# Inverse deviations as exp of -0.5 ln on ScalarE, with the table sets loaded by hand

### Which function is being tuned?

```python
def _layernorm(x, axis=-1, eps=1e-05):
    m = jnp.mean(x, axis=axis, keepdims=True)
    v = jnp.var(x, axis=axis, keepdims=True)
    return (x - m) / jnp.sqrt(v + eps)
...
def _gat_head(x, src, dst, Wh, asrc, adst):
    h = x @ Wh
    s_src = h @ asrc
    s_dst = h @ adst
    e = jax.nn.leaky_relu(s_src[src] + s_dst[dst], negative_slope=ALPHA)
    m = jax.ops.segment_max(e, dst, num_segments=N)
    ex = jnp.exp(e - m[dst])
    denom = jax.ops.segment_sum(ex, dst, num_segments=N)
    attn = ex / denom[dst]
    out = jax.ops.segment_sum(attn[:, None] * h[src], dst, num_segments=N)
    return jax.nn.elu(out)
...
x = _layernorm(x + _L0_gnn_ref(x, src, dst, ...), axis=-1)
x = _layernorm(x + _L1_gnn_ref(x, edge_index, ...), axis=-1)
x = _layernorm(x + _L2_gnn_ref(x, edge_index, ...), axis=-1)
x = _layernorm(x + _L3_gnn_ref(x, node_vec, edge_weight, edge_attr_42, ..., edge_index), axis=-1)
```

### What was edited?

In the third layer's rows ScalarE computes ln(variance + eps) where it took the root, and one step later exp(-0.5 times that), which is the inverse deviation; VectorE's reciprocal is left out. The dense groups whose root would come at or after the exponential of the third layer's weights do the same. The table sets are loaded by hand: the root's at the start, the one with logarithm and exponential ahead of the weights' exponential, the root's again behind it in the first layer, and the root's at the start of the last stage.

```diff
--- before.py
+++ after.py
@@ -418,6 +418,11 @@
                          {"x3": 6, "x3T": 2, "hT": 2, "h": 3, "y4": 3, "sq4": 1, "o": 3},
                          {"ss4": 2, "sd4": 2, "r4": 2}, ("p_x3T p_h", "p_hT p_y4"), {"h": "H", "o": "out"})
         self.biased = mem.sem("d_y4_biased")
+        self.logs_from = self.SLOTS
+
+    def by_logarithm(self, g):
+
+        return 4 * g + 20 >= self.logs_from
 
     def sp(self, sp, s):
         if (g := self.group(s, 0)) is not None:
@@ -447,8 +452,18 @@
             self.transposes("p_x3T", "x3", g)
 
     def act(self, act, s):
+        if (g := self.group(s, 21)) is not None and self.by_logarithm(g):
+            self.made(act, "sd4", g)
+            self.made(act, "r4", g, 1)
+            self.left(act, "r4", "o", g)
+            act.activation(self.buf("r4", g)[:, :], self.buf("sd4", g)[:, :], ACT.Exp, scale=-0.5).then_inc(self.S["r4"], 1)
         if (g := self.group(s, 20)) is not None:
-            self.root(act, "sd4", "ss4", "r4", g, "eps", 1.0 / F)
+            if self.by_logarithm(g):
+                self.made(act, "ss4", g)
+                self.left(act, "sd4", "r4", g)
+                act.activation(self.buf("sd4", g)[:, :], self.buf("ss4", g)[:, :], ACT.Ln, bias=self.W["eps"][:, :], scale=1.0 / F).then_inc(self.S["sd4"], 1)
+            else:
+                self.root(act, "sd4", "ss4", "r4", g, "eps", 1.0 / F)
         if (g := self.group(s, 18)) is not None:
             self.square(act, "sq4", "y4", "ss4", g)
         if (g := self.group(s, 15)) is not None:
@@ -461,7 +476,7 @@
             self.read_out(act, "x3T", "p_x3T", "p_hT", g)
 
     def dve(self, dve, s):
-        if (g := self.group(s, 21)) is not None:
+        if (g := self.group(s, 21)) is not None and not self.by_logarithm(g):
             self.inverse(dve, "r4", "sd4", "o", g)
         if (g := self.group(s, 19)) is not None:
             self.total(dve, "ss4", "sq4", ("sd4",), g)
@@ -603,6 +618,7 @@
             @block.scalar
             def _(act):
                 until = on(lambda i: beside.dense.act(act, i))
+                act.preload_act_table_set("sqrt_and_others")
                 act.wait_ge(s["attr_zeroed"], 1)
                 whole = E // F
                 edges = io["edge_attr_42"][:, EMB:EMB + RELATIONS]
@@ -914,12 +930,15 @@
         got_d.stages += 1
 
 
-def weights_of_edges(nc, io, W, D, beside, count, scale):
+def weights_of_edges(nc, io, W, D, beside, count, scale, logs_after=False):
 
 
     P = BLOCK * HEADS
     STEPS = 25
+    EXPONENTIAL = 23
     places = beside.take(STEPS, count)
+    if logs_after:
+        beside.dense.logs_from = places[EXPONENTIAL].start
     with Phase(nc) as m:
         top, keys = m.sb("top", [P, BLOCKS, F]), m.sb("keys", [P, BLOCKS, F])
         fresh = m.sb("fresh", [P, BLOCKS * F + 1])
@@ -1052,9 +1071,12 @@
             @block.scalar
             def _(act):
                 until = on(lambda i: beside.dense.act(act, i))
-                until(23)
+                until(EXPONENTIAL)
+                act.preload_act_table_set("natural_log_exp_and_others")
                 act.wait_ge(s["shifted"], 2)
                 act.activation(D["scores"][:, :, :], D["scores"][:, :, :], ACT.Exp, scale=scale).then_inc(s["weights_ready"], 1)
+                if not logs_after:
+                    act.preload_act_table_set("sqrt_and_others")
                 until(STEPS)
 
 
@@ -1181,6 +1203,23 @@
             wait(act, s["inverse_dev_full"], j)
             self.nc.scalar.activation(self.dev[:, :], self.kept[j % 2][:, :, 1:2].rearrange("p t a -> p (t a)"), ACT.Sqrt,
                                       bias=self.W["eps"][:, :]).then_inc(s["dev_full"], 1)
+
+    def logarithm(self, act, t):
+        s = self.s
+        if ends_pass(t):
+            j = t // UNROLL
+            act.wait_ge(s["moments_kept"], j + 1)
+            wait(act, s["inverse_dev_full"], j)
+            self.nc.scalar.activation(self.dev[:, :], self.kept[j % 2][:, :, 1:2].rearrange("p t a -> p (t a)"), ACT.Ln,
+                                      bias=self.W["eps"][:, :]).then_inc(s["dev_full"], 1)
+
+    def exponential(self, act, t):
+        s = self.s
+        if ends_pass(t):
+            j = t // UNROLL
+            act.wait_ge(s["dev_full"], j + 1)
+            wait(act, s["normal_full"], UNROLL * j)
+            self.nc.scalar.activation(self.inverse[:, :], self.dev[:, :], ACT.Exp, scale=-0.5).then_inc(s["inverse_dev_full"], 1)
 
     def rows_of(self, dve, out, y, t):
         s, u = self.s, t % UNROLL
@@ -1761,7 +1800,9 @@
                         wait(act, s["root_multiplied"], t - 1)
                         act.copy(x3T[v][:, :], p_T[v][:, 0:F]).then_inc(s["x3T_full"], 1)
                     if (t := at(k, 13)) is not None:
-                        norm.deviation(act, t)
+                        norm.logarithm(act, t)
+                    if (t := at(k, 14)) is not None:
+                        norm.exponential(act, t)
                 over_all_tiles(step, places, lambda i: beside.dense.act(act, i))
 
             @block.vector
@@ -1771,7 +1812,6 @@
                         norm.keep(dve, t)
                     if (t := at(k, 17)) is not None:
                         y = plane(D["Y"], t, 0, F)
-                        norm.invert(dve, t)
                         norm.rows_of(dve, y, y, t)
                     if (t := at(k, 6)) is not None and ends_pass(t):
                         j, a, b = pass_of(t)
@@ -1948,6 +1988,8 @@
 
             @block.scalar
             def _(act):
+                if not hidden:
+                    act.preload_act_table_set("sqrt_and_others")
                 for k in range(STEPS):
                     if hidden and (t := at(k, 5)) is not None:
                         v = t % 2
@@ -2068,7 +2110,7 @@
             hidden_rows(nc, io, W, D, beside)
             output_rows(nc, io, W, D, beside)
             gat_messages(nc, io, W, D, beside)
-            weights_of_edges(nc, io, W, D, beside, 24, 1.0)
+            weights_of_edges(nc, io, W, D, beside, 24, 1.0, logs_after=True)
             gat_rows(nc, io, W, D, beside)
         weights = Memory(nc, stack)
         w_rel1, D["w_rel2c"] = weights.sb("w_rel1", [F, RELATIONS, F]), weights.sb("w_rel2c", [F, RELATIONS, F])
```

### Where does the old version spend its time?

How to read it: one execution, slowest core, us unless ns; L and a number is a source line. 1 busy time by engine, 2 the same in 40 slices (tenths; PEclk the granted TensorE clock), 3 DMA queues, 4 the chain that set the end, 5 groups by cost and what they waited for, 6 DMA issues and landing times. The chain is left out here.

```text
span 2352.0 us, 50423 instructions
## 1 busy us (share of the span) xinstructions
PE 2027.5 (86%) x12267; PEld 1577.1 (67%) x12267; DVE 1857.5 (79%) x6252; ACT 1516.9 (64%) x4936; POOL 1332.7 (57%) x1631
## 2 busy tenths in 40 slices
PE   4999999999677759997888996577779999799995
PEld 4887888888555549995666995456546666455553
DVE  4777999999679858886775776588868888698885
ACT  2778777777578857775666884577734444355553
POOL 2555888886233345545875771322156656478886
PEclk9999999999889969999999998999889999899997
DMA  6776888877544445656775554344343333222221
GB/s 133 226 236 219 268 263 265 263 260 241 161 136 145 144 134 176 186 165 197 245 235 175 187 188 133 112 138 156 131 124 88 85 87 88 66 57 63 66 66 37
DMA packets 289328, 372.96 MB, mean 159 GB/s; under 512 B 58598, under 2 KB 142321, under 8 KB 289044
## 3 DMA queue, kind: packets, MB, share of 16 engines
q1 hardware_dynamic: 251426, 319.08, 42.7%
q0 software_dynamic: 25088, 50.17, 7.5%
q10 hardware_dynamic: 12530, 0.50, 0.4%
HBM read 165.12 MB, written 205.75 MB: 158 GB/s over the span
## 5 line engine op out<-in xcount | busy, mean ns | idle before, releaser
L2004 DVE SCALAR_TENSOR_TENSOR phase_added<-phase_p_w,relation,phase_added 128x128 f32<-128x128 f32 x1176 | 337.9, 344 | 10.5 <-PE phase_p_w L1918 7.8
L1918 PE MATMUL phase_p_w<-w_rel,phase_rowsT 128*128 128x512 f32 (+1 forms) x588 | 254.2, 525 | 0.4 <-ACT phase_rowsT L1970 0.4
L482 POOL TENSOR_TENSOR phase_o<-phase_y,phase_r 128x512 f32<-128x512 f32 x98 | 105.6, 1078 | 244.1 <-DVE phase_r L288 243.2
L1918 PE MATMUL phase_p_w<-w_rel2c,phase_rowsT 128*128 128x512 f32 (+1 forms) x588 | 239.5, 526 | 0.4 <-ACT phase_rowsT L1970 0.4
L262 ACT ACTIVATE phase_sq<-phase_y 128x512 f32<-128x512 f32 x294 | 181.6, 632 | 67.5 <-DVE phase_y L395 64.0
L813 POOL DMA_INDIRECT phase_rows<-H,src_row x196 | 191.7, 978 | 56.3 <-issue 37.9
L813 POOL DMA_INDIRECT phase_rows<-X,src_row x196 | 187.2, 955 | 60.5 <-PE phase_p_T L1603 36.1
L325 PEld LDWEIGHTS phase_p_h<-W2c,phase_g 128*128 128x128 f32 x1568 | 198.1, 203 | 33.9 <-issue 33.9
L325 PE MATMUL phase_p_h<-W2c,phase_g 128*128 128x128 f32 x1568 | 204.7, 287 | 14.3 <-DVE phase_y L386 14.3
L332 PE MATMUL phase_p_g<-phase_x1T,W 128*128 128x512 f32 x392 | 204.8, 604 | 1.9 <-PEq L703 1.3
L408 POOL TENSOR_TENSOR phase_x<-phase_y,phase_r 128x512 f32<-128x512 f32 x98 | 104.5, 1067 | 175.8 <-DVE phase_r L288 174.9
(11 more groups left out here) (268 smaller groups left out, 6431.4 us busy)
## 6 DMA issues: line engine op xcount, KB each, us to landing
H<-phase_h SPq DMA_DIRECT2D x196, 256.0 KB, 3.0
X<-phase_x SPq DMA_DIRECT2D x196, 256.0 KB, 3.8
phase_same<-same_keys SPq DMA_DIRECT2D x168, 256.0 KB
phase_xT<-in_x_columns SPq DMA_DIRECT2D x98, 256.0 KB, 3.7
Z<-phase_x SPq DMA_DIRECT2D x98, 256.0 KB, 2.5
phase_x<-X SPq DMA_DIRECT2D x98, 256.0 KB
out<-phase_o SPq DMA_DIRECT2D x98, 256.0 KB
H<-R SPq DMA_DIRECT2D x48, 256.0 KB, 2.5
```

The source lines that it names most:

```text
L1918: nc.tensor.matmul(p_w[(PARTS * (t % UNROLL) + n) % BANKS][:, 0:b - a, :], rowsT[v][:, :], w[:, a:b, :], start=True, stop=True).then_inc(s ...
L2004: nc.vector.scalar_tensor_tensor(out=added[v][r % 2][:, :], in0=p_w[(PARTS * (t % UNROLL) + n) % BANKS][:, r % RG, :], scalar=plane(D["rel ...
```

### How fast was the old version?

| | |
|---|---|
| median of 3 runs | 2356.27 us (2355.0 to 2358.4) |
| the profiled execution | 2354.13 us, span 2352.0 us |
| PE, DVE busy | 2027.5 us (86%), 1857.5 us (79%) |
| ACT, POOL busy | 1516.9 us (64%), 1332.7 us (57%) |
| mean DMA rate | 159 GB/s |
| table loads at the exponential of `gat_rows` (L1757) and at the norm's root (L1182) | 30.8 us (x24) and 29.5 us (x23) |
| where those of L1757 lie | 1504.5 to 1696.6 us of the span |

### Faster or slower?

The kernel now needs 1.1% less time.

The changed kernel took 2328.75 us (median of 4 runs, 2326.7 to 2331.34) against 2355.64 us for the kernel before (4 runs, 2350.91 to 2358.4), 26.9 us less. The ratio is 0.9888, 95% interval 0.9869 to 0.9908. The profiled execution took 2331.34 us, with a span of 2329.1 us.

What follows compares the result with a forecast made beforehand. VectorE and ScalarE were both taken as full in the third layer's rows, VectorE alone after the change. At 95% busy, 14.5 us per 120 us window, 23 over 193, came off 2356 us: 2333 us, range 2320 to 2345.

Steps and rivals of the forecast that it cites:

- the deviation's wait: Third layer's edge rows: VectorE's 27.0 us waiting behind the second load, with 3.9 of reciprocals, caps the gain at 31 us.
- VectorE alone bounds the stage afterwards: Third layer's rows: with ScalarE's loads gone VectorE is the only bound, 100.2 us of work taking 105.5 at 95% busy.
- The size of the gain, 23 us: Third layer's rows: 14.5 us won in a 120 us window, 23 over 193; 14 at 90% busy, 32 at 100%.
- the reciprocals' move: Third layer's rows: 22 reciprocals of 177 ns leave VectorE, 3.9 us.
- What ScalarE has left: Third layer's rows: ScalarE falls to about 105 us of 193, with an added exponential of about 297 ns per pass, 7 us.
- a handful of other loads: Outside the third layer's rows: hand-placed loads remove a few others, under 4 us and mostly in idle time.
- The way to a slower kernel: Third layer's rows: later inverse, 24 waits of 2 us, costs 48 against 31 gained, about 2373 us; chance of slower 0.03.
- the stages before and behind are unchanged: Stages around the third layer's rows: unchanged and starting when this one ends, so the gain should reach the end.

### Why was the prediction right?

The forecast was 2333 us, in 2320 to 2345; measured were 2328.75, a gain of 26.9 us where 23 were forecast.

**Main cause.** In the third layer's rows ScalarE switched its table set twice per pass of four tiles, 46 loads of 1283 ns, 59 us from 1505 to 1698 us of the span, and VectorE and TensorE waited behind them: VectorE 27.0 us for the root, TensorE 37.7 us for the copies of the running sum. The change removed them by taking logarithm and exponential from one set, and the two waits fell to 5.1 and 3.2 us. With only the loads taken away (an exponential in place of the root, which gives other values, and the reciprocals left on VectorE) the kernel took 2330.3 us. With two loads per pass put back into the changed kernel, of the set already there, it took 2368.9 us. The granted clock of TensorE rose too, from 0.97 and 0.91 in two windows of the stage to 1.00 and 0.97, but with one load per pass put back ahead of the logarithm it stayed at 1.00 and 0.97 while 14.6 of the 28.4 us won between the first and the last exponential of the elu were lost again.

The Trainium skill, "ScalarE: Activation LUTs", section "Table sets: the hidden batching unit", says that one set holds both exp and ln, while exp and sqrt lie in different sets. The trace agrees: five loads are left in the whole changed kernel, none of them between the first and the last pass.

The same page, section "What ACT_TABLE_LOAD costs", gives 1283 ns for a load and a drain of about 1380 ns with it, 2.66 us for every switch. Here the first number is met by every load; the drain isn't seen. This is a switch in the kernel before (start, length, engine, line):

```profile
1643.01 0.25 ACT L1762 COPY phase_x3T<-phase_p_T 128x128 f32<-128x128 f32 x1
1643.27 1.28 ACT L1182 ACT_TABLE_LOAD   x1
1644.57 0.30 ACT L1182 ACTIVATE phase_norm_dev<-phase_norm_moments_kept,eps 128x4 f32<-128x4 f32 x1
```

The copy ended at 1643.26, and the root began 0.02 us after the load's end. Over the stretch ScalarE stood idle for 0.4 us ahead of all 24 loads for the elu's exponential together, and for 0.4 ahead of the 22 for the root. By 1.28 us a switch the sum came out; the measurement decides.

**That the deviation's wait was the price.** The forecast took VectorE's 27.0 us of waiting for the root and 3.9 us of reciprocals as the ceiling, 31 us. Right: the wait fell to 5.1 us in the changed kernel, the stretch between the first and the last exponential of the elu got 28.4 us shorter (192.1 to 163.7), and the kernel 26.9.

**That VectorE alone bounds the stage afterwards, at 95% busy.** Right: it was busy for 114.1 of 120 us, and ScalarE for 58%.

**The size of the gain, 23 us.** This term was mis-sized. It was scaled up from a 120 us window in which VectorE was 86% busy (102.6 us); over 1500 to 1700 us it had been busy for 163.4 of 200 us, 82%, so there was more idle time to win than the window showed. These are the two windows of the kernel before beside it (length, busy us and count of PE, PEld, DVE, ACT, POOL; PEclk; DMA share; GB/s):

```profile
1500.00:1540.00 40.00, 27.43 (x180) 23.03 (x180) 28.78 (x91) 30.13 (x73) 14.47 (x26) 0.96 0.38 120
1660.00:1700.00 40.00, 27.65 (x165) 23.39 (x164) 32.00 (x119) 31.63 (x72) 7.72 (x13) 0.83 0.34 109
```

VectorE's work over the whole stretch was 157.6 us; without the 3.9 us of reciprocals and at 95% busy, that gives 161.8 us, a gain of 30, and the stretch gave 28.4. VectorE's work fell by less than what left it. The change also took 14 reciprocals of the dense groups from it, 2.4 us that the forecast didn't count, yet its busy time over the stretch went only from 157.6 to 155.6 us, as its own instructions got longer (see the last section).

**That the reciprocals' move adds up to 3.9 us.** Less: the stretch was 165.8 us with them on VectorE and 163.7 without, those of the dense groups included.

**What ScalarE has left.** The added exponential was put at 297 ns each and 7 us in all; it took 211 ns and 4.6 us. ScalarE was to fall to about 105 us, where the forecast's own terms give 101; it was busy for 96.1 us of the stretch.

**That a handful of other loads go, under 4 us and mostly in idle time.** Their number is right: besides the 46 there were 8 loads before, and 5 are left in the changed kernel, 3.8 us less. No gain of it is seen, as the stretch began 2.5 us later.

**The way to a slower kernel, that the inverse comes one step later on ScalarE and VectorE waits 2 us for it 24 times.** Not met: VectorE waited for it 5.1 us in 11 waits. With the inverse one step earlier the kernel took 2327.5 us, 1.3 less. The reason given, that ScalarE with its loads gone runs ahead, fits: it waited 19.6 us for VectorE ahead of the elu's exponential. But the warning had a core: with two loads per pass present the kernel with the pair of logarithm and exponential is the slower one, 2368.9 us against 2356.1 with root and reciprocal. There the place of the inverse wasn't to blame, as moving it one step earlier left the kernel at 2369.5, beside 2359.6 for the kernel before. Nor is the pair to blame for all of it: of the 14.7 us between the two profiled spans 5.4 lie in the stretch, and the rest arises outside it, as below.

**That the stages before and behind are unchanged, so that the whole gain reaches the end.** By their code they nearly are, yet the changed kernel's profile starts the products of the third layer's sums 4.5 us later (1499.3 against 1494.8 us). The profiles of the changed kernel and of its six variants all do so, by 4.5 to 8.3 us, and most of it arises by the end of the first layer's rows, whose last product starts at 841.0 against 836.5. One cause is seen there, small: the root's set, loaded by hand right behind the weights' exponential, stands ahead of four of the dense groups' instructions that had gone before it. Whether the rest belongs to the change or to the one profiled execution of the kernel before wasn't tried, and stays open. Behind the stretch the changed kernel took 657.1 us against 654.1; why is open too. So of the 28.4 us won in the stretch 22.9 are left between the two profiled spans.

### What carries over to other kernels?

Count the table loads in each stage, and look at who waits behind them: a load of 1283 ns costs what the queue's free time doesn't take up. In one profile each, that was about 0.35 us of the stretch per load where ScalarE would otherwise wait for its input, 0.6 us ahead of a result that the bounding engine needs, and 0.7 per load with both there. The kernels' times don't part the two places: a single load per pass cost about 0.5% of the time in either. Bring a stage's functions into one set before moving single small instructions between engines; the exp and ln pair pays here because it removes the loads: with two loads per pass put back, the changed kernel took 0.6% longer than the kernel before. When scaling a gain from a window, take the busy share of the whole stretch.

### What did the hardware show beyond that?

**A load of the set that is already active isn't free.** All 47 loads of the active set that were put back between 1508 and 1710 us took 1283 ns each.

**VectorE's instructions grew beside GpSimd's.** The elu's last sum on VectorE (two inputs in SBUF, 128x512) takes 0.69 us as a rule and took up to 1.53 in the changed kernel, three times in 24. Two of its instances from the timeline (start, length, engine, line):

```profile
1533.14 1.11 POOL L497 TENSOR_TENSOR phase_o<-phase_y,phase_r 128x512 f32<-128x512 f32 x1 [7.89 <-ACT phase_r L459]
1533.27 1.53 DVE L1821 SCALAR_TENSOR_TENSOR Y<-phase_grown,Y 128x512 f32<-128x512 f32 x1
...
1650.33 0.69 DVE L1821 SCALAR_TENSOR_TENSOR Y<-phase_grown,Y 128x512 f32<-128x512 f32 x1
```

The long one began 0.13 us after GpSimd's scaling of a dense group and ran on past its end; so did the other two. Five more took 0.90 us, each while GpSimd made messages. Over the stretch the mean of this instruction rose from 712 to 835 ns, and that of VectorE's rows from 366 to 388 ns (1.9 us over 85). GpSimd's messages rose from 438 to 500 ns. These are the instruction's groups in the kernel before, from 1505 to 1698 us, and in the changed one, from 1508 to 1672:

```profile
L1781 DVE SCALAR_TENSOR_TENSOR Y<-phase_grown,Y 128x512 f32<-128x512 f32 x24 | 17.1, 712 | 3.8 <-ACT phase_grown L1757 3.8
...
L1821 DVE SCALAR_TENSOR_TENSOR Y<-phase_grown,Y 128x512 f32<-128x512 f32 x24 | 20.0, 835 | 0.1
```

With the inverse one step earlier the instruction's mean was 683 ns and its longest 899. It still fell on GpSimd's scaling, four times over its whole length, and kept its 0.69 us; there it was the scaling that got longer, with 1.73 us each time and a mean of 1335 ns against 1109 in the changed kernel. So the cost of the overlap fell on one engine or the other. What decides which isn't shown.

The Trainium skill, "GPSIMD Engine Reference", section "Specifications", says that GpSimd shares its SBUF interfaces with VectorE, with contention for VectorE instructions that have two SBUF inputs. The trace agrees that the two disturb each other, with 1.53 against 0.69 us for the same instruction, and shows that the price can fall on GpSimd in its place.
